# Expert gates spread over the partitions by one bf16 product each instead of four fp32 transposes

## The diff under test

The gate is split into three bf16 numbers that add up to it: the high part is copied by ScalarE, the rest is taken by VectorE, its high part copied by ScalarE, and the last part taken by VectorE (g3, 24 numbers a pixel). TensorE turns the 24 rows once in bf16, ScalarE copies them to SBUF (g3T), and for each expert one bf16 product with a constant selector (gsel, 24 rows) adds the three parts and spreads them over the 128 partitions. The turn of the gates for the bias moves from slot 15 to 17, and the eight experts from slots 16 to 23 to slots 18 to 25. The copies g3 and the selector are new; g3T shares its memory with rcT.

```diff
--- before.py
+++ after.py
@@ -42,7 +42,7 @@
 STEPS = IMG * IMG
 CONV_STEPS = 20
 ROUTE = 17
-CONSTS = 37
+CONSTS = 41
 
 
 
@@ -145,7 +145,9 @@
         rsy = sb("rsy", [P, WINS * TILES])
         rsv = sb("rsv", [P, TILES, WINS])
         rc = sb("rc", [P, TILES, 2])
-        rcT = sb("rcT", [2, PIX])
+        rg = sb("rg", [PARTS * EXPERTS, PIX])
+        rcT = rg[0:2, :]
+        g3T = rg[:].bitcast(BF16)[:, 0:PIX]
         x1 = sb("x1", [P, PIX])
         xc = sb("xc", [P, PIX])
         sq = sb("sq", [P, PIX])
@@ -157,6 +159,9 @@
         gate = sb("gate", [P, TILES, EXPERTS])
         gate_rs = sb("gate_rs", [P, TILES, EXPERTS])
         gT = sb("gT", [EXPERTS, PIX])
+        g3 = sb("g3", [P, TILES, PARTS, EXPERTS], BF16)
+        grest = sb("grest", [P, TILES, EXPERTS])
+        gsel = sb("gsel", [PARTS * EXPERTS, EXPERTS], BF16)
         xg = sb("xg", [P, 2, PIX])
         xa = sb("xa", [P, PIX])
         xb = sb("xb", [P, PIX])
@@ -173,6 +178,7 @@
 
         ps = ctx.enter_context(nc.psum_tensor("ps", [P, 8, 512], F32))
         psA = ps[:, 0:2, :]
+        psG3 = ps[0:PARTS * EXPERTS, 0, :].bitcast(BF16)
         psP = ps[:, 2:4, :]
         psS = ps[:, 2:4, :].rearrange("p b (t c) -> p (b t) c", c=256)
         psT = ps[:, 2:4, :].rearrange("p b c -> p (b c)").bitcast(BF16)
@@ -198,7 +204,7 @@
             lnA_mean lnA_cent lnA_sq lnA_var lnA_v lnA_rs
             lnB_mean lnB_cent lnB_sq lnB_var lnB_v lnB_rs lnB_bc lnB_xn
             lnC_mean lnC_cent lnC_sq lnC_var lnC_v lnC_rs lnC_bc lnC_xn
-            logit_mm route_step gap_ready exp_ready gates g_ready gs_ready g_turned gT_ready g_spread xg_ready moe_mm xa_ready
+            logit_mm route_step gap_ready exp_ready gates g_ready gs_ready g_hi g_rest g_mid g_lo g3_turned g3T_ready g_turned gT_ready g_spread xg_ready moe_mm xa_ready
             conv_mm xb_ready wx_mm wx_ready stats_ready xb_stored wx_stored
             bn_step bn_v bn_rs z_loaded z_ready z_bits fill_ready step_mm y_ready res_loaded out_ready out_stored""".split()
         S = {n: sem(n) for n in names}
@@ -231,9 +237,10 @@
         X1 = 1
 
         A_SLOTS, B_SLOTS, C_SLOTS = (1, 2, 5, 7, 8, 8), (28, 29, 30, 31, 33, 34), (36, 36, 38, 39, 42, 43)
-        LOGIT, G_COPY, G_TURN = 5, 14, 15
+        G_REST, G_LO = 15, 16
+        LOGIT, G_COPY, G_TURN = 5, 14, 17
         ROUTE_SLOTS = [9 + part // 2 for part in range(11)]
-        XG = [16, 17, 18, 19, 20, 21, 22, 23]
+        XG = [18, 19, 20, 21, 22, 23, 24, 25]
         AHEAD = 3
         VARY = [(0, 4), (4, 8), (8, WINS)]
         XA, XB, STATS = 27, 35, 45
@@ -477,6 +484,11 @@
                                       channel_multiplier=1))
             for e in range(EXPERTS):
                 done(pl.memset(rank[:, :, e:e + 1], float(e - EXPERTS)))
+            done(pl.memset(gsel[:], 0.0))
+            for s in range(PARTS):
+
+                done(pl.affine_select(out=gsel[:], in_=gsel[:], compare_op=ALU.not_equal, fill=1.0, base=-EXPERTS * s,
+                                      pattern=[[-1, EXPERTS]], channel_multiplier=1))
             assert n[0] == CONSTS
 
             def power(tag, out_, in_, i):
@@ -739,6 +751,10 @@
                     m = turn(psR[:, n % 3, P * t:P * t + P], rsv[:, t, n:n + 1].to_broadcast([P, P]), ident[:])
                 m.then_inc(S["rs_spread"], 1)
 
+            def gate_spread(e):
+
+                pe.matmul(psA[:, 0, :], gsel[:, e:e + 1].to_broadcast([PARTS * EXPERTS, P]), g3T, start=True, stop=True).then_inc(S["g_spread"], 1)
+
             def back_pe(s, i, main):
 
                 ln_pe("lnA", A_SLOTS, s, x1, "x1_ready", i)
@@ -748,20 +764,24 @@
                     for t in range(TILES):
                         m = pe.matmul(psL[:, t, :], xc[:, P * t:P * t + P], rw[:], start=True, stop=True)
                     m.then_inc(S["logit_mm"], 1)
-                if s in [G_TURN] + XG[:-1]:
-                    e = ([G_TURN] + XG).index(s)
-                    if e:
-                        pe.wait_ge(S["xg_ready"], i * EXPERTS + e)
-                    else:
-                        pe.wait_ge(S["gs_ready"], i + 1)
-                    for t in range(TILES):
-                        m = turn(psA[:, 0, P * t:P * t + P], gate_rs[:, t, e:e + 1].to_broadcast([P, P]), ident[:])
-                    m.then_inc(S["g_spread"], 1)
+                if s == XG[0]:
+                    pe.wait_ge(S["g3T_ready"], i + 1)
+                    gate_spread(0)
+                if s in XG[:-1]:
+                    e = XG.index(s) + 1
+                    pe.wait_ge(S["xg_ready"], i * EXPERTS + e)
+                    gate_spread(e)
                 if s == G_TURN:
                     pe.wait_ge(S["g_ready"], i + 1)
                     for t in range(TILES):
                         m = turn(psA[0:EXPERTS, 1, P * t:P * t + P], gate[:, t, :], ident[:])
                     m.then_inc(S["g_turned"], 1)
+                    pe.wait_ge(S["g_hi"], i + 1)
+                    pe.wait_ge(S["g_mid"], i + 1)
+                    pe.wait_ge(S["g_lo"], i + 1)
+                    for t in range(TILES):
+                        m = turn(psG3[:, P * t:P * t + P], g3[:, t].rearrange("p s e -> p (s e)"), ident_b[:])
+                    m.then_inc(S["g3_turned"], 1)
                 if s in XG:
                     e = XG.index(s)
                     pe.wait_ge(S["xg_ready"], i * EXPERTS + e + 1)
@@ -793,7 +813,7 @@
                         if o + AHEAD == 4 * NB:
                             pe.wait_ge(S["eT_ready"], 4 * i + 3)
                         if o + AHEAD < OFFS:
-                            e_spread(o + AHEAD, 2 if 8 <= o < G_TURN else 1)
+                            e_spread(o + AHEAD, 2 if 8 <= o < 15 else 1)
                     if NORM <= s < NORM + WINS:
                         n = s - NORM
                         if main:
@@ -851,7 +871,7 @@
                                 mm.then_inc(S["rc_turned"], 1)
                             if n == 4:
                                 pe.wait_ge(S["rcT_ready"], i + 1)
-                                pe.matmul(psF, brow[:], rcT[:], start=False, stop=False)
+                                pe.matmul(psF, brow[:], rcT, start=False, stop=False)
                         if front and n == 3:
                             turn_e(m, 0)
                         if front and n == 5:
@@ -958,9 +978,17 @@
                     ac.wait_ge(S["gs_ready"], i + 1)
                     ac.wait_ge(S["g_turned"], i)
                     ac.activation(gate[:], psG, ACT.Copy).then_inc(S["g_ready"], 1)
+                if s == G_COPY:
+                    ac.wait_ge(S["gs_ready"], i + 1)
+                    ac.activation(g3[:, :, 0, :], gate_rs[:], ACT.Copy).then_inc(S["g_hi"], 1)
+                if s == G_REST:
+                    ac.wait_ge(S["g_rest"], i + 1)
+                    ac.activation(g3[:, :, 1, :], grest[:], ACT.Copy).then_inc(S["g_mid"], 1)
                 if s == G_TURN:
                     ac.wait_ge(S["g_turned"], i + 1)
                     ac.activation(gT[:], psA[0:EXPERTS, 1, :], ACT.Copy).then_inc(S["gT_ready"], 1)
+                    ac.wait_ge(S["g3_turned"], i + 1)
+                    ac.activation(g3T, psG3[:, 0:PIX], ACT.Copy).then_inc(S["g3T_ready"], 1)
                 ln_act("lnB", B_SLOTS, s, i)
                 ln_act("lnC", C_SLOTS, s, i)
                 if s == STATS:
@@ -1000,7 +1028,7 @@
                         mid_act(m)
                     if s == SUM + 2 and main:
                         ac.wait_ge(S["rc_turned"], i + 1)
-                        ac.activation(rcT[:], psA[0:2, 1, :], ACT.Copy).then_inc(S["rcT_ready"], 1)
+                        ac.activation(rcT, psA[0:2, 1, :], ACT.Copy).then_inc(S["rcT_ready"], 1)
                     if s == SUM + 3 and front:
                         parts_act(m, 0)
                         turned_act(m, 0)
@@ -1288,6 +1316,13 @@
                 for part, slot in enumerate(ROUTE_SLOTS):
                     if s == slot:
                         route(i, part)
+                if s == G_REST:
+                    ve.wait_ge(S["g_hi"], i + 1)
+                    ve.tensor_tensor(grest[:], gate_rs[:], g3[:, :, 0, :], ALU.subtract).then_inc(S["g_rest"], 1)
+                if s == G_LO:
+                    ve.wait_ge(S["g_mid"], i + 1)
+                    ve.wait_ge(S["g_rest"], i + 1)
+                    ve.tensor_tensor(g3[:, :, 2, :], grest[:], g3[:, :, 1, :], ALU.subtract).then_inc(S["g_lo"], 1)
                 if s in XG:
 
                     e = XG.index(s)
```

## The computation

```python
# layer 0: attention in 3 x 3 windows, then eight experts, of which each token takes two
x = x + window_attention(ln_c(x))
t = to_tokens(x)
n = ln_t(t)
probs = softmax(n @ router_w + router_b)
top_p, top_i = top_k(probs, 2)
top_p = top_p / sum(top_p)
t = t + sum_k top_p[k] * (n @ expert_w[top_i[k]] + expert_b[top_i[k]])
x = from_tokens(t)
# layer 1: a convolution over the channels with 20 steps, then a recurrence over the 4096 tokens
x = x + conv_over_channels(ln_c(x))
t = to_tokens(x)
x = from_tokens(t + scan(sigmoid(wx_t + y @ V.T)))
```

## The kernel as it stood

| | before |
|---|---|
| median of 3 executions | 8147.86 us (8146.34 to 8149.38) |
| the profiled execution | 8154.06 us, span 8152.3 us |
| granted TensorE clock | 0.976 of full speed |
| busy share of the span: TensorE, VectorE, ScalarE, GpSimd | 88%, 59%, 29%, 45% |
| the gated copies xg on VectorE, 512 of them | 351.8 us busy, 687 ns each, 280.6 us idle before them, of which TensorE's turns ended 261.3 us |
| the turns of gate_rs on TensorE, 2048 of them | 328.7 us, 284 ns each |

### Its profile

How to read it: one execution, slowest core, us unless ns; L and a number is a source line. 1 busy time by engine, 2 the same in 40 slices (tenths; PEclk the granted TensorE clock), 3 DMA queues, 4 the chain that set the end, 5 groups by cost and what they waited for, 6 DMA issues and landing times.

```text
span 8152.3 us, 170010 instructions
## 1 busy us (share of the span) xinstructions
PE 7205.1 (88%) x61196; PEld 3607.4 (44%) x61901; DVE 4814.8 (59%) x8044; ACT 2340.4 (29%) x6594; POOL 3632.9 (45%) x2669
## 2 busy tenths in 40 slices
PE   6888889888888888888888888888899999999998
PEld 3444444444444444444444444444444444444444
DVE  5878887888788878887888888888600000000000
ACT  1222222222222222222222222222133333333333
POOL 4665666566556655665566566656300000000000
PEclk8999999999999999999999999999899999999999
DMA  0000000000000000000000000000000000000000
GB/s 14 12 12 18 12 12 12 18 12 12 12 17 12 12 16 13 12 12 16 13 12 12 16 13 12 12 16 13 16 18 23 23 23 23 21 23 23 23 23 18
DMA packets 149313, 128.85 MB, mean 16 GB/s; under 512 B 16024, under 2 KB 116512, under 8 KB 149280
## 3 DMA queue, kind: packets, MB, share of 16 engines
q1 hardware_dynamic: 149280, 128.43, 5.1%
HBM read 78.07 MB, written 50.33 MB: 16 GB/s over the span
## 4 chain that ended last, share of the span: by engine, by line
PE 38%; issue 32%; DVE 15%; POOL 10%; DMA 2%; ACT 2%; DVEq 0%; POOLq 0%; SPq 0%; ACTq 0%
PE ps L557 8%; POOL prod_p L497 7%; PE ps L771 4%; PE ps L722 4%; PE ps L840 3%; PE ps L644 3%; PE ps L808 3%; DMA out<-hs 2%; PE ps L563 2%; PE ps L615 2%; POOL rs L485 1%; DVE win L1209 1%; POOL hs L364 1%; PE ps L705 1%; DVE win L1213 1%
## 5 line engine op out<-in xcount | busy, mean ns | idle before, releaser
L497 POOL TENSOR_TENSOR prod_p<-q,k_pad 128x512 f32<-128x512 f32 x768 | 1131.6, 1508 | 484.8 <-DVE win L1213 475.2
L294 DVE TENSOR_SCALAR ps<-hs,tiny 128x256 f32<-128x256 f32 x128 | 93.7, 733 | 2117.8 <-ACT hs L348 2114.1
L336 PE MATMUL ps<-spread,ident_b 128*128 128x512 bf16 x3415 | 1327.6, 390 | 0.2 <-issue 0.2
L328 PE MATMUL ps<-hs,v_rec 128*32 128x8 f32 x32768 | 1017.8, 186 | 211.7 <-ACT hs L348 208.9
L348 ACT ACTIVATE hs<-ps 128x8 f32<-128x8 f32 x4096 | 725.9, 177 | 1521.1 <-PE ps L328 1521.1
L328 PEld LDWEIGHTS ps<-hs,v_rec 128*32 128x32 f32 x32768 | 644.7, 108 | 1115.5 <-ACT hs L348 1115.1
L364 POOL TENSOR_TENSOR hs<-hs 128x256 f32<-128x256 f32 x128 | 109.2, 853 | 2137.2 <-ACT hs L348 2137.2
L1328 DVE TENSOR_TENSOR ev<-ps,v_pad 128x512 f32<-128x512 f32 x1280 | 847.8, 685 | 82.8 <-PE ps L722 78.6
L722 PE MATMUL ps<-eT,spread 120*128 120x512 bf16 x2048 | 644.2, 394 | 150.3 <-DVE win L1328 127.9
L543 POOL TENSOR_TENSOR rsy<-vary,minus_half 128x16 f32<-128x16 f32 (+1 forms) x192 | 433.2, 2268 | 554.9 <-DVE vary L1163 554.9
L695 PE MATMUL ps<-rT,spread 72*128 72x512 bf16 x1408 | 415.3, 392 | 290.3 <-DVE win L1337 290.3
(11 more groups left out here) (217 smaller groups left out, 11621.5 us busy)
## 6 DMA issues: line engine op xcount, KB each, us to landing
xh<-x_halo SPq DMA_DIRECT2D x64, 384.0 KB, 3.3
xres<-x_halo SPq DMA_DIRECT2D x64, 256.0 KB, 3.4
xb_scratch<-xb SPq DMA_DIRECT2D x64, 256.0 KB, 3.6
wx_scratch<-wx SPq DMA_DIRECT2D x64, 256.0 KB, 2.0
hs<-wx_scratch SPq DMA_DIRECT2D x32, 512.0 KB, 3.9
hs<-xb_scratch SPq DMA_DIRECT2D x32, 512.0 KB, 4.2
out<-hs SPq DMA_DIRECT2D x32, 512.0 KB, 4.9
ok<-valid SPq DMA_DIRECT2D x64, 20.0 KB, 1.7
```

Of the source, the lines that this page charges most:

```text
L328: m = pe.matmul(psZ[32 * g:32 * g + 32, h, IMGS * j:IMGS * (j + 1)], v_rec[:, 32 * g:32 * g + 32], prev, start=False, stop=True, skip_grou ...
L336: pe.matmul(ps[:, 7, :], ident_b[:], spread[:, 0:4, :], start=True, stop=True, skip_group_check=True)
L497: pl.tensor_tensor(rows(prod_p[:, n % POOL_RING, :]), rows(q[:]), head_shift(k_pad, SEQ[BY_POOL[n]]), ALU.mult).then_inc(S["prod_pool"], 1)
```

## A guess before measuring

TensorE was taken to set the expert stretch's pace, with VectorE carrying delay to the round's end: 0.6 us later plus 0.3 for pauses, some 0.9 us in 64 rounds, 58 us, giving 8205 us, range 8075 to 8290.

## Measured

Run time went up by 1.9%.

The changed kernel takes 8307.2 us (8298.59 to 8315.68) against 8148.62 us (8146.34 to 8152.95) for the kernel before: a ratio of 1.0194, 95% interval 1.0176 to 1.0212. It is slower, as forecast, but by 159 us instead of 58, and outside the range of 8075 to 8290 us.

The account below looks back on a forecast made before the run.

Parts of the forecast that it names:

- The late start: Start of the expert stretch: the first gate passes five steps in turn, so the first gated copy comes 3.9 us later.
- one link: Splitting the gates: the middle part queues on ScalarE behind the key copy, and VectorE waits about 1.2 us for it.
- The way to the other side: Expert loop: parts ready in ev's shadow, 1.30 us pace from the start, 1.5 us a round saved, 8050 us; faster: 0.33.
- The eight copies in 9.9 us: Expert loop: one bf16 product replaces four turns, saving 0.22 us, slot about 1.30; eight copies take 9.9 us instead of 12.6.
- The sum: End of the expert stretch: late first copy and shorter eight copies together end the stage 0.6 us later.
- The clock: Expert stretch: TensorE's added pauses may cost 0.3 us more.
- The round carries it all: After the expert stretch: VectorE carries the delay, some 0.9 us, to the round's end, 58 us in 64 rounds.

## Review

### Why the prediction had the direction right and the size wrong

The change replaces the four fp32 turns that spread each expert's gate by one bf16 product over 24 rows, behind a split of the gates, a turn and a copy, and moves the experts two slots later in a round. It made the kernel 1.94% slower, 8307 against 8149 us.

**The main cause.** A round is 2.30 us longer because the experts start 3.80 us later and the new product does not pay that back: the eight gated copies took 11.72 us instead of 12.59, and the end of the stretch gave 0.60. (A gated copy is VectorE's product of the tokens with one expert's gate.) It does not pay for two reasons that the runs isolate. A product over 24 rows between products over 128 leaves weight loads uncovered, so that a slot of the loop took 1.59 us, where four turns took 1.51; contracted over 128 rows, with zeros in 104 of them, it took 1.29 us and the kernel 8250 us. And the pauses in which TensorE waits for the first gates were followed by half clock in the loop in 22 of 58 rounds; with spare products in those pauses (a spreading product repeated with no use of its result) no round had it there and the kernel took 8273 us, and with both edits 8187 us. Of the 2.30 us the 24 rows make 1.05, the half clock 0.72, and the late start, less what a loop without these two losses gives back, 0.53.

**The late start: the chain right but for one link, the figure partly luck.** The forecast was a first gated copy 3.9 us later, for q's product, the turns, the copies and the new product standing in a row; it came 3.80 us later on average. But the forecast counted from a round in which TensorE was at half clock ahead of the first gate, with the copy 3.11 us behind the finished gates (gate_rs, at 2991.73):

```profile
2990.00:2994.00 4.00, 3.14 (x8) 1.54 (x8) 3.17 (x8) 0.48 (x2) 4.00 (x5) 0.69 0.00 0
```

The third figure from the end, 0.69, is the granted clock of those 4 us. In rounds with half clock there it went from 3.04 to 6.42 us, 3.38 later, and in rounds with full clock from 1.56 to 5.38, 3.82 later; the mean also holds that 36 of 58 rounds had half clock there instead of 26. One link was wrong: VectorE was said to wait 1.2 us for the middle part of the gates. It waited next to nothing there; its subtraction took 1.30 us instead, beside GpSimd, and neither mattered. Without the two lower parts the kernel took 8315 us, the same. The way to the other side that the forecast named, parts ready in the shadow of ev and a pace of 1.30 us from the start, for 8050 us, came half true: the low part was ready at 2415.30, ahead of its turn at 2415.68 in one round, but the start came late all the same and the pace was 1.59.

**The eight copies in 9.9 us: the step that failed.** The forecast took 0.22 us for the product over 24 rows, from a product over 120 rows, and so 1.30 us a slot. At full clock the height of 24 rows made it 1.59. The changed kernel has half clock somewhere in the stretch in every round, so the kernels with spare products show the size, in their rounds that have full clock from the finished gates on. The sum of the window rows on VectorE (vs), which ends the stretch, starts 31.37 us into such a round of the kernel before, in the median; with 24 rows it starts at 32.95, with 128 rows at 31.90. So the rows cost 1.05 us a round, 67 us in 64. The trace of the kernel before could have warned: its bias product over 8 rows left the weights of the expert product behind it uncovered in all 64 rounds, with 0.52 us from start to start where a pass of that product takes 0.43.

**The sum: right without its working.** With 128 rows and full clock the eight copies took 9.86 us, as forecast, and the stretch ended 0.53 us later than in the kernel before at full clock, where the forecast had 0.6. But the two terms that it wrote down, a start 3.9 us later and copies 2.7 us shorter (9.9 instead of 12.6), make 1.2. The 0.6 comes out only with the end of the stretch, which gets 0.60 us shorter since the last ev then stands ahead of the last copy, and the forecast did not name that term.

**The clock: named, but too small.** 0.3 us a round was allowed for TensorE's pauses. Half clock pushed vs from 32.95 to 34.42 us on average, 1.47 us, where the kernel before loses 0.75 (31.37 to 32.12): 0.72 us more. The three terms, 0.53, 1.05 and 0.72, are the 2.30 us of the round; the forecast had 0.6, nothing and 0.3.

**The round carries it all: right.** From vs on the rounds took 58.2 us in all kernels, so nothing of the delay was made up.

**The later slots.** With the fp32 turns kept and the experts two slots later the kernel took 8188 us, 0.44% above the kernel before; the other 1.5% came with the new spread. With the new spread (one part only) in the old slots it took 8433 us: there q's product stands between the first experts and the half clock falls on it. The new spread over 128 rows with the spare products and the fp32 turns in the same slots end at the same time (8187 and 8188 us): the shorter loop then just pays for the way of the gates over a second turn, a copy and a product.

Left open: at which height a product leaves the load behind it uncovered (8 and 24 rows did among products over 128, 72 and 120 did not; nothing between was tried), and what puts half clock ahead of the first gate in one round and not in another. It lay there in 26 of 58 rounds of the kernel before, in 36 of the changed one and in none with the product over 128 rows. In one round of each of the first two TensorE is busy for 1.57 and 1.64 us of some 4 ahead of the finished gates, and no run filled that stretch.

### What to carry to other kernels

A short product is worth its columns only if its weights load behind the product ahead of it: among products over 128 rows, fill a contraction as small as these 24 up with zeros, and read the pace from start to start, weight loads included. Before a chain of fewer, shorter products is put in place of many, count the steps to the first one (turn, copy, product are three engine hand-overs) and the pauses they open, since TensorE may pay for a pause with half clock in the stretch behind it. An operation that looks costly by its duration, like a subtraction of 1.30 us on VectorE, may cost nothing where that engine would wait anyhow. And when the written terms of a forecast do not add up to its sum, as here 1.2 against 0.6, a term is missing or the sum is wrong: find out which before going on.

### What was not expected of the hardware

Two products of the same 512 columns in bf16, one over 24 rows and one over 128, differ in a mixed stream: 0.32 us against 0.22 from the start of the product to the next (with its load), and 0.96 against 0.85 for the expert product that follows. A stretch in which TensorE paused four times for 0.5 to 0.9 us, with a pause of 1.65 us some 9 us ahead of the fall, was followed by some 7 us at half clock. A subtraction of 128x32 elements took 1.30 us instead of 0.18 beside GpSimd.
